# A DLRM tower: one more table looked up by TensorE, and the order of TensorE, ScalarE and VectorE work around it

## The diff under test

- A fourth 12500-row table is looked up by TensorE, so 15 tables are looked up and 17 are gathered. The 12500-row tables now form two groups with a PSUM bank each; `select` has four multiplies and four reduces a tile. The PSUM for this comes from `zT_ps`, which now lies in `mlp_ps[0]`.
- TensorE does all lookups of tile t + 2 right after the transposes of tile t - 1, in front of any layer; the first layer follows in even tiles, the second layer and the output in odd ones.
- In even tiles piece 2 is not reduced by VectorE: TensorE sums it over the 16 with 16 accumulating float32 matmuls against the identity, which also turn it.
- ScalarE's relu pass for the 12500-row one-hots takes two blocks in one instruction.
- The raw tables are loaded into `h1`, `w2_sb`, `prod` and `zT`; the first one-hots, `select(0)`, `select(1)`, `spread(1)` and the weight loads stand elsewhere in the prologue.
- The last tile has pieces 0 and 2 summed by TensorE, each piece is turned and copied by itself, and the last first layer accumulates piece by piece.

```diff
+PLAIN = ((0, False), (1, False), (2, False), (3, False))
+ONE_ON_PE = ((0, False), (1, False), (3, False), (2, True))
+ALTERNATING = ((0, True), (1, False), (2, True), (3, False))
...
-    BLOCKS = [(n, a) for n in (LAST, *range(LAST)) for a in range(kinds[n].outer)]
-    STEPS = [(BLOCKS[0], 0)]
-    for i in range(len(BLOCKS)):
-        STEPS += [(BLOCKS[i + 1], 0)] if i + 1 < len(BLOCKS) else []
-        STEPS += [(BLOCKS[i], 1)]
+    PLANS = [ONE_ON_PE if tile % 2 == 0 else PLAIN for tile in range(LAST_TILE)] + [ALTERNATING]
+    GROUPS = []
+    for n, k in enumerate(kinds):
+        lot = 512 // (k.inner * D)
+        lots = -(-k.fields // lot)
+        lot = -(-k.fields // lots)
+        GROUPS += [(n, f, min(f + lot, k.fields)) for f in range(0, k.fields, lot)]
+    LATE = [g for g, (n, _, _) in enumerate(GROUPS) if n == LAST]
+    EARLY = [g for g, (n, _, _) in enumerate(GROUPS) if n != LAST]
+    STEPS = []
+    for n in (LAST, *range(LAST)):
+        lots = [slice(a, min(a + 2, kinds[n].outer)) for a in range(0, kinds[n].outer, 2)] if n == LAST else [
+            slice(a, a + 1) for a in range(kinds[n].outer)]
+        for i, lot in enumerate(lots):
+            if i == 0:
+                STEPS += [("distance", n, a) for a in range(lot.start, lot.stop)]
+            if i + 1 < len(lots):
+                STEPS.append(("distance", n, lots[i + 1].start))
+            STEPS.append(("one_hot", n, lot))
+            if i + 1 < len(lots):
+                STEPS += [("distance", n, a) for a in range(lots[i + 1].start + 1, lots[i + 1].stop)]
+    def number_of(tile, at):
+        return PIECES * tile + at
+    def reduced_up_to(tile, at):
+        return sum(not on_pe for t in range(tile) for _, on_pe in PLANS[t]) + sum(
+            not on_pe for _, on_pe in PLANS[tile][:at + 1])
...
-        raw = []
-        for n, k in enumerate(kinds):
-            size = k.fields * k.outer * k.inner * D
-            held = prod_flat[0:k.rows, 0:size] if n == LAST else sb(f"raw_{k.name}", [P, size])[0:k.rows, :]
-            raw.append(held.rearrange("p (a c) -> p a c", c=k.inner * D))
+        zT_flat = zT[:, :, :, :].rearrange("p b c n -> p (b c n)")
+        raw_small = [held[:, :, :].rearrange("p m n -> p (m n)") for held in (h1, w2_sb)]
+        def raw_of(n, lot):
+            k = kinds[n]
+            width = k.inner * D
+            held, first = (raw_small[n], 0) if n < LAST else (prod_flat, 0)
+            if n == LAST and lot.stop * width > PROD_BUFFERS * P * D:
+                held, first = zT_flat, lot.start
+            return held[0:k.rows, (lot.start - first) * width:(lot.stop - first) * width].rearrange(
+                "p (a c) -> p a c", c=width)
...
-        zT_ps = psum("zT_ps", [P, K1, P])
         mlp_ps = [psum(f"mlp_ps{i}", [P, 2 * HALF]) for i in range(2)]
-        rows_ps = [psum(f"rows_ps_{k.name}", [P, k.fields * D * k.inner]) for k in kinds]
+        rows_ps = [psum(f"rows_ps{g}", [P, 512]) for g in range(len(GROUPS))]
+        zT_ps = mlp_ps[0][:, :].rearrange("p (c n) -> p c n", n=P)
         y_ps = mlp_ps[1][:, HALF:HALF + TILES]
+        end_zT_ps = [bank[:, 0:P] for bank in (emb_ps[(LAST_TILE + 1) % 2], mlp_ps[0], mlp_ps[1],
+                                               emb_ps[LAST_TILE % 2])]
+        end_h1_ps = [rows_ps[m][:, 0:P] for m in range(K2)]
+        assert len(GROUPS) == K2
...
+            sp.wait_ge(tables_loaded[len(tables) - 1], 32)
             load_wide(sp, 1)
             for tile in range(SLOTS):
                 load_dense(sp, tile)
+            sp.wait_ge(low_made, KINDS - 1)
...
-            def one_hot(n, half, a):
+            def one_hot(n, half, lot):
                 k = kinds[n]
-                act.wait_ge(dist_made[n], k.outer * (half - (1 if n == LAST else 2)) + a + 1)
-                nc.scalar.activation(hot_of(n, half % 2, a), hot_of(n, half % 2, a), ACT.Relu,
-                                     bias=const[0:k.rows, 0:1], scale=-1.0).then_inc(hot_made[n], 1)
+                act.wait_ge(dist_made[n], k.outer * (half - (1 if n == LAST else 2)) + lot.stop)
+                blocks = hot[n][0:k.rows, half % 2, lot, :]
+                nc.scalar.activation(blocks, blocks, ACT.Relu, bias=const[0:k.rows, 0:1],
+                                     scale=-1.0).then_inc(hot_made[n], lot.stop - lot.start)
...
+            def copy_end_sums(at):
+                c = PLANS[LAST_TILE][at][0]
+                act.wait_ge(end_transposed, at + 1)
+                nc.scalar.copy(zT[:, LAST_TILE // 2 % 2, c, P:2 * P], end_zT_ps[at]).then_inc(end_copied, 1)
...
+            def layers_end(turn):
+                for m in range(K3):
+                    second_relu(turn, m)
+                copy_y(turn)
...
-            ONE = 2 * kinds[LAST].outer
-            for (n, a), step in STEPS[0:ONE // 2]:
-                (distance, one_hot)[step](n, 1, a)
+            ONE = len([x for x in STEPS if x[1] == LAST])
+            hot_steps(1, 0, 2)
             spread(0)
-            for (n, a), step in [x for x in STEPS[ONE // 2:] if x[0][0] == LAST]:
-                (distance, one_hot)[step](n, 1, a)
+            hot_steps(1, 2, 8)
+            spread(1)
+            hot_steps(1, 8, ONE)
             act.wait_ge(weights_loaded, 16 * 6)
             MID = len(STEPS) // 2
@@ -312,34 +381,31 @@
                 begin, end = ((0, MID), (MID, len(STEPS)))[t % 2]
                 if t:
                     copy_sums(t - 1)
-                hot_steps(half, begin, begin + 4)
-                if t < LAST_TILE:
+                hot_steps(half, begin, begin + 3)
+                if 0 < t < LAST_TILE:
                     spread(t + 1)
-                if t >= 2 and (t % 2 == 0 or t == LAST_TILE):
-                    turn = t // 2 - 1 if t < LAST_TILE else len(TURNS) - 2
-                    if t == LAST_TILE:
-                        copy_y(turn - 1)
-                    hot_steps(half, begin + 4, begin + 6)
+                if t == LAST_TILE:
+                    layers_end(t // 2 - 1)
                     for m in range(K2):
-                        first_relu(turn, m)
-                        hot_steps(half, begin + 6 + m, begin + 7 + m)
-                    second_relu(turn, 0)
-                    hot_steps(half, begin + 10, begin + 12)
-                    second_relu(turn, 1)
-                    hot_steps(half, begin + 12, end)
+                        first_relu(t // 2, m)
+                    copy_end_sums(0)
+                    layers_end(t // 2)
+                elif t >= 2 and t % 2 == 0:
+                    hot_steps(half, begin + 3, begin + 8)
+                    for m in range(K2):
+                        first_relu(t // 2 - 1, m)
+                        hot_steps(half, begin + 8 + m, begin + 9 + m if m + 1 < K2 else end)
                 else:
-                    hot_steps(half, begin + 4, begin + 8)
+                    hot_steps(half, begin + 3, end - 2)
                     if t >= 3:
-                        copy_y(t // 2 - 1)
-                    hot_steps(half, begin + 8, end)
+                        layers_end(t // 2 - 1)
+                    hot_steps(half, end - 2, end)
             turn = len(TURNS) - 1
-            copy_sums(LAST_TILE)
-            copy_y(turn - 1)
+            for at in range(1, PIECES):
+                copy_end_sums(at)
             for m in range(K2):
                 first_relu(turn, m)
-            for m in range(K3):
-                second_relu(turn, m)
-            copy_y(turn)
+            layers_end(turn)
...
-                        if i + 1 == len(tables):
-                            first_one_hots(0, range(KINDS))
                         dve.wait_ge(high_made, i + 1)
-                        nc.vector.tensor_tensor(raw[n][:, lot, :], raw[n][:, lot, :],
-                                                parts[n][0:kinds[n].rows, lot, 0, :],
+                        nc.vector.tensor_tensor(raw_of(n, lot), raw_of(n, lot), parts[n][0:kinds[n].rows, lot, 0, :],
                                                 ALU.subtract).then_inc(rest_made, 1)
+                    if i == KINDS - 1:
+                        first_one_hots(0, range(LAST))
+                    if i == KINDS:
+                        first_one_hots(0, [LAST])
...
-            def multiply(tile, piece):
-                s, number = tile % SLOTS, PIECES * tile + piece
+            def multiply(tile, at):
+                s, number, piece = tile % SLOTS, number_of(tile, at), PLANS[tile][at][0]
                 o = prod[:, number % PROD_BUFFERS, :]
                 if number >= PROD_BUFFERS:
-                    dve.wait_ge(reduced, number - PROD_BUFFERS + 1)
+                    before, there = (number - PROD_BUFFERS) // PIECES, (number - PROD_BUFFERS) % PIECES
+                    if not PLANS[before][there][1]:
+                        dve.wait_ge(reduced, reduced_up_to(before, there))
+                    elif before < LAST_TILE:
```

(201 more changed lines are left out.)

12 lines of the change are left out of this document (7 added, 5 removed).

## What the kernel has to compute

```python
def reference(dense_ctx, ids, tbl_0, ..., tbl_31, W_top1, b_top1, W_top2, b_top2, W_top3):
    e = jnp.stack([tbl_f[ids[:, f]] for f in range(32)], axis=1)   # 2048 x 32 x 16
    row, col = all pairs i < j of the 32 fields                    # 496 pairs
    z = jnp.sum(e[:, row, :] * e[:, col, :], axis=2)
    h = jnp.concatenate([z, dense_ctx], axis=1)                    # 2048 x 512
    h = jnp.maximum(h @ W_top1 + b_top1, 0.0)                      # 512 x 512
    h = jnp.maximum(h @ W_top2 + b_top2, 0.0)                      # 512 x 256
    return h @ W_top3                                              # 256 x 1
```

## Baseline

| | before |
|---|---|
| time, median of 3 runs | 408.08 us (407.23 to 408.3) |
| the profiled execution's own time | 406.22 us |
| its span | 404.4 us |
| VectorE (DVE) busy | 347.6 us, 86% |
| GpSimd (POOL) busy | 276.9 us, 68% |
| TensorE (PE) busy | 273.8 us, 68% |
| ScalarE (ACT) busy | 240.3 us, 59% |
| mean granted TensorE clock | 0.856 of full speed |
| chain that ended last | POOL 38%, DVE 25%, issue 16%, PE 14% |

### One profiled run, no edit

How to read it: one execution, slowest core, us unless ns; L and a number is a source line. 1 busy time by engine, 2 the same in 40 slices (tenths; PEclk the granted TensorE clock), 3 DMA queues, 4 the chain that set the end, 5 groups by cost and what they waited for, 6 DMA issues and landing times.

```text
span 404.4 us, 7371 instructions
## 1 busy us (share of the span) xinstructions
PE 273.8 (68%) x3056; PEld 251.8 (62%) x3056; DVE 347.6 (86%) x280; ACT 240.3 (59%) x310; POOL 276.9 (68%) x292
## 2 busy tenths in 40 slices
PE   0058756445995779936993769844994899464956
PEld 0058756434895659935993659843894889343856
DVE  4499599999479996999689995999589999999960
ACT  3439986495559872996379763987269421102312
POOL 5787777777777777777777777777777777772000
PEclk9999995958799589968898889968799599776978
DMA  7993001131010300121110300130010011100000
GB/s 197 255 272 99 10 8 9 8 98 7 8 9 8 98 8 8 10 58 47 9 9 8 99 8 8 10 98 7 8 9 8 7 8 9 8 7 3 0 2 1
DMA packets 17859, 15.62 MB, mean 39 GB/s; under 512 B 10193, under 2 KB 15665, under 8 KB 17826
## 3 DMA queue, kind: packets, MB, share of 16 engines
q1 hardware_dynamic: 8338, 12.71, 10.6%
q0 software_dynamic: 9216, 2.38, 7.7%
q10 hardware_dynamic: 272, 0.07, 0.1%
HBM read 15.06 MB, written 0.07 MB: 37 GB/s over the span
## 4 chain that ended last, share of the span: by engine, by line
POOL 38%; DVE 25%; issue 16%; PE 14%; DMA 3%; ACT 3%; DVEq 1%; ACTq 0%
POOL emb L221 38%; DVE prod L434 13%; DVE z L448 8%; PE mlp_ps L522 7%; PE rows_ps L493 6%; DMA emb<-table,ids_all 2%; DVE emb L420 2%; DVE picked L412 1%; ACT hot L239 1%; ACT hot L232 1%; PE mlp_ps L531 1%; DVEq L63 0%; ACT h L270 0%; DMA ids_first<-ids 0%; DVE prod L439 0%
## 5 line engine op out<-in xcount | busy, mean ns | idle before, releaser
L221 POOL DMA_INDIRECT emb<-table,ids_all x270 | 256.5, 950 | 82.3 <-issue 81.4
L493 PE MATMUL rows_ps<-parts,hot 125*128 125x160 bf16 (+2 forms) x2496 | 151.1, 228 | 34.4 <-DVE hot L401 24.9
L493 PEld LDWEIGHTS rows_ps<-parts,hot 125*128 125x128 bf16 x2496 | 147.7, 105 | 37.7 <-DVE hot L401 25.0
L448 DVE TENSOR_REDUCE z<-prod 128x128 f32<-128x2048 f32 x64 | 140.2, 2213 | 0.0
L434 DVE TENSOR_TENSOR prod<-emb_ps,emb 128x2048 f32<-128x2048 f32 x64 | 136.3, 2151 | 0.0
L232 ACT ACTIVATE hot<-wide,const 125x768 bf16<-125x768 f16 (+2 forms) x94 | 99.1, 1061 | 7.3 <-DMA wide<-numbers_dram 7.2
L522 PE MATMUL mlp_ps<-zT,w_sb 128*128 128x256 f32 (+1 forms) x288 | 78.0, 438 | 32.8 <-ACT h L270 32.1
L239 ACT ACTIVATE hot<-hot,const 125x768 bf16<-125x768 bf16 (+2 forms) x94 | 99.4, 1065 | 0.0
L522 PEld LDWEIGHTS mlp_ps<-zT,w_sb 128*128 128x128 f32 x288 | 62.6, 242 | 45.9 <-ACT h L270 34.9
L412 DVE TENSOR_TENSOR picked<-rows_ps,mask 128x384 f32<-128x384 f32 (+2 forms) x48 | 26.2, 591 | 32.9 <-PE rows_ps L493 32.9
L506 PE MATMUL zT_ps<-ident,z 128*128 128x128 f32 x64 | 14.2, 364 | 59.1 <-DVE z L448 59.1
(11 more groups left out here) (23 smaller groups left out, 61.2 us busy)
## 6 DMA issues: line engine op xcount, KB each, us to landing
wide<-numbers_dram SPq DMA_DIRECT2D x8, 896.0 KB
emb<-table,ids_all POOLq DMA_INDIRECT x270, 2.4
prod<-tables SPq DMA_DIRECT2D x3, 700.0 KB
w_sb<-w SPq DMA_DIRECT2D x1, 1024.0 KB
w_sb<-w SPq DMA_DIRECT2D x1, 512.0 KB
raw<-tables SPq DMA_DIRECT2D x1, 350.0 KB
raw<-tables SPq DMA_DIRECT2D x1, 336.0 KB
emb<-table,ids_first POOLq DMA_INDIRECT x18
```

Source lines behind the costliest of these rows:

```text
L221: nc.gpsimd.indirect_dma_start(emb[:, s, f * D:(f + 1) * D], None, gathered_tables[f - LOOKED], bass.IndirectOffsetOnAxis(ap=at, axis=0)). ...
L448: nc.vector.reduce_sum(z[:, s, piece * P:piece * P + count], prod[:, number % PROD_BUFFERS, 0:count * D].rearrange("p (q d) -> p q d", d=D ...
L493: last = nc.tensor.matmul(rows_ps[n][:, f * k.inner * D:(f + 1) * k.inner * D], hot[n][0:k.rows, half % 2, a, f * HALF + i * P:f * HALF + ...
```

## Expected

The prediction took GpSimd's gathers to bound the kernel. From 408 us it took 20 for gathers, 4.4 for reduces, 2 for VectorE's earlier start and 3.5 for the tail, and added 3 for stalls: 381 us, range 371 to 393.

## Timing with the edit

Run time went up by 8.3%.

| | before | after |
|---|---|---|
| time, median | 407.65 us (406.97 to 408.3) | 442.93 us (439.48 to 443.32) |
| ratio | | 1.083, 95% interval 1.077 to 1.090 |
| the profiled execution's own time, its span | 406.22, 404.4 us | 442.55, 440.7 us |
| TensorE busy, mean clock | 273.8 us, 0.856 | 360.8 us, 0.934 |
| VectorE busy | 347.6 us | 338.5 us |

A forecast was written before the change was run, and what follows sets the result against it.

The forecast's parts named there:

- a piece summed by TensorE costs 3.8 us, like the 32 half-products of a layer that took 3.82 us: In each pair of tiles, TensorE's sum of one piece was priced at 3.8 us, from 32 half-products that took 3.82.
- a share of 3 us for new stalls: Across the kernel, 3 us were added for new stalls between GpSimd, VectorE and TensorE, including little for the prologue.
- TensorE's 42 us in a pair of tiles: In each pair of tiles, TensorE was to need 34 + 8 = 42 us, against 42.6 us for 34 gathers.
- TensorE's clock: In the tile pairs, TensorE has hardly any slack unless its clock rises from 0.76 to the busy half's 0.94.
- 4.4 us off for two reduces less: In the last tile, VectorE was to have two reduces less, 2 x 2.2 = 4.4 us saved.
- The term of 2 us: In the last tile, VectorE starts late; lookups ahead of the layers were to return 2 us of that.
- The third term, 3.5 us: In the tail behind 391.3 us, transposing and multiplying piece by piece was to cut 13 us to about 9.5.
- Little on a prologue that has one more table: In the prologue, the fourth looked-up table was to cost little, within the 3 us put on new stalls.
- The gain of 20.1 us from 16 gathers fewer: On GpSimd, 16 gathers removed at 1.255 us each were to save 20.1 us, all on the path.
- the gathers are the bound: In the tiles, GpSimd's 18 gathers set 22.6 us a tile; VectorE needs about 20 us and stays below GpSimd.
- The route by which it might be slower: TensorE becomes the bound at low clock, 46.5 us a pair, giving 408 us, or 412 with longer prologue; slower 0.03.
- The rival for the main cause: In the tiles, 30 more lookup matmuls and lookups ahead of layers overload TensorE: without most sums, above 430 us; no chance given.

## Afterwards

### Why the prediction was wrong

It forecast 381 us, in a range of 371 to 393, with 0.95 for faster; the kernel took 442.9 us.

- **The main cause of the loss is the piece that TensorE sums over the 16 floats of each product: with all ten sums given back to VectorE the kernel took 397.1 us, 45.8 us less, and was 2.6% faster than before.** The step that failed is "a piece summed by TensorE costs 3.8 us, like the 32 half-products of a layer that took 3.82 us". These read their weights from neighbouring floats; the sums read every 16th one, and a sum took 7.1 us. The forecast put this work at nothing but a share of 3 us for new stalls, since TensorE's 42 us in a pair of tiles were to fit under 42.6 us of gathers. With 7.1 in place of 3.8 the same count gives 45.3 us, which doesn't fit, and a pair took 44.8. The size of the matmul says nothing of this. With the same matmuls on neighbouring floats a sum's weight loads fell to 3.7 us and the kernel took 406.3 us: 36.7 of the 45.8 us are due to the step of 64 bytes alone (one run).
- **The sum was priced as load on TensorE only, when it was a link between three engines.** VectorE saves a reduce of 2.2 us by it, but its third product in the next tile needs the buffer that the sum still reads, and it waited up to 6.9 us each time; ScalarE, which makes the one-hots in order behind the copy of the sums, waited 55.9 us in all for them. TensorE's clock did rise as the prediction hoped, from a mean of 0.856 to 0.934, and that did not help, since a sum takes 7 us at full clock. Even at 3.7 us a sum was a loss: 406.3 us with them and 397.1 us without, and VectorE's products still waited 22.8 us for them.
- **The last tile lost where the forecast had gains.** The prediction took 4.4 us off for two reduces less. Two sums of 7 us came in their place, directly in the chain, and the last three tiles took 85.3 us in place of 67.6. With no sums in the other tiles, giving back this tile's two took the time from 410.9 to 397.1 us. The term of 2 us, for VectorE to start this tile earlier once the lookups stand ahead of the layers, rested on no wait: in the kernel before, VectorE was busy with tile 14 until it began tile 15. The third term, 3.5 us for turning and multiplying piece by piece, was about right: from VectorE's last reduce to the end the three variants without any sum took 8.8, 9.8 and 10.8 us, where it had been 13.2.
- **"Little on a prologue that has one more table" was wrong by 19 us.** The products of tile 1 started at 86.4 in place of 67.4 us. Of this, 12.8 us came from ScalarE: its copy of tile 1's rows now stands in the midst of the one-hots for tile 2, and waited there 9.7 us for gathers. Put behind the one-hots, with the sums as they were, tile 1 started at 73.6 us and the time was 431.0 us (one run).
- **The gain of 20.1 us from 16 gathers fewer arrived only in part.** The price of a gather was right. But one gather at the end of tile 0 or the start of tile 1 took 10.8 us, beside 10.5 us of VectorE's subtractions that split the tables; tile 1's gathers started about 11 us later, and the last gather ended 9.2 us earlier and not 20. That the gathers are the bound was also only half true: without sums VectorE, 20.56 us a tile with the larger selection (20.1 before), had no idle time from tile 1 on, since it had started late. Without sums, and with the copy behind the one-hots, the kernel took 390.8 us; the other 10 us up to the forecast are about what the long gather took beyond its usual 0.94 us. No run removed it, so that they would have come back isn't shown.
- **The route by which it might be slower was named, and priced too low.** The prediction spoke of TensorE as the bound with pairs of tiles of 46.5 us and a time of 408 to 412 us, and gave it and everything else on that side 0.03. From one wait for a sum to the next the trace shows up to 46.7 us (228.84 to 275.50), and 269.0 / 6 = 44.8 us a pair on average, 2.2 us more than 34 gathers take. It left out that the same sums stand three times in the tail, and it should have had a larger chance, as the text itself counted 42 us of TensorE in a pair of 42.6.
- The rival for the main cause, the 30 lookup matmuls more in a tile and the lookups ahead of the layers, falls: with both in place and no sums, TensorE was 90% busy in a pair of 41.1 us, shorter than the 44.9 us of before.

What stays open: whether VectorE's subtractions, which start and end with the gather of 10.8 us in the changed kernel and every variant of it, hold it; it came too when the loads of the prologue were issued earlier, and no run moved the subtractions. How much of the sums' cost on neighbouring floats is TensorE's time and how much the held buffer wasn't separated; a fourth product buffer wasn't tried.

### What to carry to other kernels

Price a float32 matmul by its weight load, and the load by how it walks through memory: look for a row of the same type and the same step, and where there is none, keep the sum for a test of its own. Work moved from a busy engine to a less busy one is a gain only if nothing waits at the handover; count the buffers that it holds and what stands in order behind each wait, above all in the last tile, where nothing hides it. A wait for a transfer belongs behind the work that doesn't need it. When one instruction of a row of equal ones takes ten times as long, set it beside what the other engines do from its start to its end.

### What the runs showed of the hardware that was not expected

- Float32 weight loads of 128 columns took 192 ns with neighbouring floats and 312 ns with a step of 64 bytes, at the full TensorE clock; a chain of 32 such half-products took 3.7 us with neighbouring floats and 7.1 us with the step.
- The stepped load hardly depends on the clock. At the lower level (0.50 granted, 1.2 GHz) the layers' loads from neighbouring floats took 338 ns (370.5 to 373.5 us of the run without sums) in place of 190; the sum at 397.26 us of the changed kernel began at that level, its loads there took 310 to 338 ns, and the whole sum 7.08 us.
- The Trainium skill, "TensorE: Matmul & The Clock Gate", section "LDWEIGHTS (loading the stationary operand)", gives the load as columns / 1.2 in ns, 107 for 128 columns. The bf16 loads of the lookups agree with a mean of 105 ns; the float32 loads don't, and there the measurement decides.
- One indirect gather of 128 rows of 64 bytes took 10.80 us, where the others take 0.94, as the 17th or 18th gather and with 10.80 or 10.81 us in all seven traces of the changed kernel and its variants. Its ends go with those of six VectorE subtractions with two inputs in SBUF, standing back to back: it ends 0.81 to 0.82 us after the last. That they hold it wasn't tested.
